# Larger bins and groups in the message stage of a graph network kernel

## The diff under test

Bins have 96 nodes for 80, groups 768 nodes and 768 edges for 640. A group still has 8 bins in two halves; there are 66 groups for 79. The products of six tiles of edge features don't fit in one PSUM bank of 512, so the sixth goes into the bank of the edge features, and TensorE waits for VectorE's last addition before it overwrites that bank. VectorE's addition for the gathered rows takes two instructions. y has one buffer in place of two, and its load is issued behind those of the edge rows. VectorE scales y behind the first addition to the loaded rows and the accumulation of squares, no longer ahead of them. The squares lie in a buffer that is shared with other stages. The finish stage takes two banks for a group, in a ring of three groups for six.

```diff
-GE = 5 * P
+GE = 6 * P
-BIN = 80
-BINS = N // BIN
+BIN = 96
+BINS = -(-N // BIN)
-BIN_SHIFT, BIN_MUL, BIN_SHIFT2 = 4, 3277, 14
+BIN_SHIFT, BIN_MUL, BIN_SHIFT2 = 5, 683, 11
...
-        y = sb("y", [P, 2, WP2, C])
-        sq, acc = sb("sq", [P, HALF, C]), sb("acc", [P, HALF, C])
+        y = sb("y", [P, WP2, C])
+        sq, acc = v.squares, sb("acc", [P, HALF, C])
...
-                def load_q_y(i, u):
+                def load_q(i, u):
                     g = number(i, u)
                     sp_wait(q_mm, 2 * (g - 1))
...
-                    sp_wait(y_done, g - 1)
+
+                def load_y(i, u):
+                    g = number(i, u)
+                    sp_wait(y_done, g)
...
                 def step(i):
-                    for u in groups(i):
+                    for u in range(U):
                         if exists(*at(i, u, 1)):
-                            load_q_y(*at(i, u, 1))
+                            load_q(*at(i, u, 1))
                         if exists(*at(i, u, LEAD2 - 1)):
                             edge_loads(*at(i, u, LEAD2))
                         if exists(*at(i, u, 2)):
                             load_rows(*at(i, u, 2))
+                        if exists(*at(i, u, 1)):
+                            load_y(*at(i, u, 1))
...
-                    rows = got[:, u % R, :, 0:C]
-                    dve.tensor_tensor(rows, rows, ps_f[:, 0:WP2 * C].rearrange("p (k c) -> p k c", k=WP2), ALU.add).then_inc(rows_ready, 1)
+                    rows, rest = got[:, u % R, 0:FIRST, 0:C], got[:, u % R, FIRST:WP2, 0:C]
+                    dve.tensor_tensor(rows, rows, ps_f[:, 0:FIRST * C].rearrange("p (k c) -> p k c", k=FIRST), ALU.add)
+                    dve.tensor_tensor(rest, rest, ps_ef[:, EXTRA:EXTRA + (WP2 - FIRST) * C].rearrange("p (k c) -> p k c", c=C), ALU.add
+                                      ).then_inc(rows_ready, 1)
...
                             finish_rows(*at(i, u, LEAD2 - 1))
-                        scale_y(i, u)
                         add_q(i, u, 0)
                         if not is_first(i, u):
                             accumulate(*at(i, u, -1), 1)
+                        scale_y(i, u)
                         add_y(i, u)
...
                     if part == 0:
                         wait(pe, ea_in[r], 16 * (times(i, u, R) + 1))
+                        wait(pe, rows_ready, j)
...
-                        m = pe.matmul(ps_f[:, k * C:k * C + WIDE], ef[:, k * P:(k + 1) * P], v.w_ef[:, :], start=True, stop=True)
+                        if k < FIRST:
+                            m = pe.matmul(ps_f[:, k * C:k * C + WIDE], ef[:, k * P:(k + 1) * P], v.w_ef[:, :], start=True, stop=True)
+                        else:
+                            c = EXTRA + (k - FIRST) * C
+                            m = pe.matmul(ps_ef[:, c:c + C], ef[:, k * P:(k + 1) * P], v.w_ef[:, 0:C], start=True, stop=True)
...
-    BANKS = 6
+    BANKS = 3
+    PER = WP2 // 2
...
-                        wait(pe, fin_ready, g - U + 1)
+                        wait(pe, fin_ready, g - BANKS + 1)
```

More of the change, by code:

```diff
@@ L115, in program @@
         rows4 = keep("rows4", [P, 4 * C])
-        shared = keep("shared", [P, NODE_GROUPS * 3 * W])
-        kept = shared[:, :].rearrange("p (g k) -> p g k", k=3 * W)
+        shared = keep("shared", [P, 2 * EDGE_GROUPS * T + HALF * C])
+        kept = shared[:, 0:NODE_GROUPS * 3 * W].rearrange("p (g k) -> p g k", k=3 * W)
         tiles = EDGE_GROUPS * T
         src3, dst_f = shared[:, 0:tiles].bitcast(I32), shared[:, tiles:2 * tiles]
+        squares = shared[:, 2 * tiles:2 * tiles + HALF * C].rearrange("p (w c) -> p w c", c=C)
         grams = keep("grams", [C, 2, A1])
@@ L132, in program @@
         v.ea_n = ea_t
-        v.s_sum = s_sum
+        v.s_sum, v.squares = s_sum, squares
         v.bin_starts, v.src3, v.dst_f = bin_starts, src3, dst_f
@@ L1759, in message_phase @@
     STEPS = GROUPS // U
-    assert GROUPS == STEPS * U + 1
+    assert GROUPS == STEPS * U
     NB1 = BIN + 1
@@ L1766, in message_phase @@
     NODES = A1
-    HW = BW * NB1 + A1 - NB1
+    HW = BW * NB1
+    FIRST = 5
+    EXTRA = CUT * P
+    assert NODES == NB1 and FIRST * C + WIDE - C <= 512 and EXTRA + (WP2 - FIRST) * C <= 512
     with ExitStack() as st:
@@ L1794, in message_phase @@
         gathered, rows_stored = ([sem(f"{n}{r}") for r in range(R)] for n in ("gathered", "rows_stored"))
-        q_in, y_in = ([sem(f"{n}{u}") for u in range(2)] for n in ("q_in", "y_in"))
+        q_in = [sem(f"q_in{u}") for u in range(2)]
+        y_in = sem("y_in")
         s_stored = sem("s_stored")
@@ L1822, in pipe @@
                 body(i)
-            for i in range(STEPS - 2, STEPS + 1):
+            for i in range(STEPS - 2, STEPS):
                 body(i)
-        def groups(i):
-            return range(1 if is_last(i, STEPS + 1) else U)
         def is_first(i, u):
@@ L1833, in is_end @@
         def is_end(i, u):
-            return is_last(i, STEPS + 1)
+            return is_last(i, STEPS) and u == U - 1
         with nc.Block() as block:
@@ L1854, in load_q_y @@
                                  ).then_inc(q_in[u % 2], 16)
-                    sp_wait(y_done, g - 1)
+                def load_y(i, u):
+                    g = number(i, u)
+                    sp_wait(y_done, g)
                     k = NWIN - WP2 * (GROUPS - 1) if is_end(i, u) else WP2
-                    sp.dma_start(y[:, u % 2, 0:k, :], v.pqy_tab[bass.ds(g * GE, k * P), 2 * C:3 * C].rearrange("(w p) c -> p w c", p=P)
-                                 ).then_inc(y_in[u % 2], 16)
+                    sp.dma_start(y[:, 0:k, :], v.pqy_tab[bass.ds(g * GE, k * P), 2 * C:3 * C].rearrange("(w p) c -> p w c", p=P)
+                                 ).then_inc(y_in, 16)
                 def load_rows(i, u):
@@ L1867, in load_rows @@
                     if not exists(*need):
-                        need = (STEPS, 0)
+                        need = (STEPS - 1, U - 1)
                     for a in (at(*need, -d) for d in range(R)):
@@ L1886, in _ @@
                     if u == LEAD2 - 2:
-                        load_q_y(0, 0)
+                        load_q(0, 0)
+                        load_y(0, 0)
                         load_rows(0, 0)
@@ L1977, in scale_y @@
                     k = NWIN - WP2 * (GROUPS - 1) if is_end(i, u) else WP2
-                    wait(dve, y_in[u % 2], 16 * (times(i, u, 2) + 1))
-                    dve.tensor_tensor(y[:, u % 2, 0:k, :], y[:, u % 2, 0:k, :], v.rows4[:, 0:C].unsqueeze(1).to_broadcast([P, k, C]),
+                    wait(dve, y_in, 16 * (number(i, u) + 1))
+                    dve.tensor_tensor(y[:, 0:k, :], y[:, 0:k, :], v.rows4[:, 0:C].unsqueeze(1).to_broadcast([P, k, C]),
                                       ALU.mult).then_inc(y_scaled, 1)
@@ L1986, in add_y @@
                     wait(dve, y_scaled, g + 1)
-                    dve.tensor_tensor(x1, x1, y[:, u % 2, 0:k, :].rearrange("p w c -> p (w c)"), ALU.add).then_inc(y_done, 1)
+                    dve.tensor_tensor(x1, x1, y[:, 0:k, :].rearrange("p w c -> p (w c)"), ALU.add).then_inc(y_done, 1)
                 for u in range(LEAD2 - 1):
@@ L2011, in _ @@
                 pipe(dve, step)
-                accumulate(STEPS, 0, 1)
+                accumulate(STEPS - 1, U - 1, 1)
                 dve.wait_ge(acc_done, 2 * GROUPS)
@@ L2093, in _ @@
                 pipe(pe, step)
-                aggregate(STEPS, 0, 1)
+                aggregate(STEPS - 1, U - 1, 1)
                 pe.wait_ge(tail, 1)
@@ L2176, in _ @@
                 pipe(act, step)
-                take_sums(STEPS, 0, 1)
-                store_sums(STEPS, 0)
-                square(STEPS, 0, 1)
+                take_sums(STEPS - 1, U - 1, 1)
+                store_sums(STEPS - 1, U - 1)
+                square(STEPS - 1, U - 1, 1)
                 act.wait_ge(s_stored, 16 * GROUPS)
@@ L2188, in finish_phase @@
     STEPS = GROUPS // U
-    BANKS = 6
+    BANKS = 3
+    PER = WP2 // 2
+    assert GROUPS == STEPS * U and PER * C + P - C <= 512
     FW = P
@@ L2201, in finish_phase @@
         ps_w = st.enter_context(nc.psum_tensor("ps_wfin", [P, 512], F32))
-        ps_o = st.enter_context(nc.psum_tensor("ps_ofin", [P, BANKS * 512], F32))
+        ps_o = st.enter_context(nc.psum_tensor("ps_ofin", [P, BANKS * 2 * 512], F32))
         sums_in = [sem(f"sums_in{u}") for u in range(U)]
@@ L2210, in pipe, with is_end, windows, bank @@
             body(0)
-            with engine.Fori(1, STEPS) as i:
+            with engine.Fori(1, STEPS - 1) as i:
                 body(i)
[L2213 to L2219, removed]
+            body(STEPS - 1)
+        def is_end(i, u):
+            return is_last(i, STEPS) and u == U - 1
+        def windows(i, u):
+            return K_END if is_end(i, u) else WP2
+        def bank(u, w):
+            return (u % BANKS) * 1024 + w // PER * 512 + w % PER * C
         with nc.Block() as block:
@@ L2243, in step @@
                 def step(i):
```

(23 more changed lines are left out.)

## The computation

```python
h = relu(layernorm(x))
x = x + segment_mean(h[src], dst)            # layer 0
h = relu(layernorm(x))
# layer 1; mlp = relu(h @ W + b), then batch norm over the rows
node_feat = mlp(h, W_node)
edge_feat = mlp(edge_attr, W_edge)           # edge_attr: 50000 x 4
message = mlp(concat([h[src], h[dst], edge_feat], axis=1), W_msg)
x = x + segment_sum(message, dst) + node_feat
```

## Where the time went without the edit

| what | value |
|---|---|
| median of the runs | 1847.32 us |
| the profiled execution | 1857.3 us, span 1855.8 us |
| TensorE busy over the span | 1475.4 us (80%) |
| VectorE, ScalarE, GpSimd busy | 65%, 51%, 46% |
| message groups | 79 |
| loads of edge rows (one for each bin) | 632 of 49.0 KB |
| per group: store of edge rows, q, y, sums | 245, 240, 240, 280 KB |
| gathers of p rows, message stage | 395 |

### Profiler output for the unedited kernel

How to read it: one execution, slowest core, us unless ns; L and a number is a source line. 1 busy time by engine, 2 the same in 40 slices (tenths; PEclk the granted TensorE clock), 3 DMA queues, 4 the chain that set the end, 5 groups by cost and what they waited for, 6 DMA issues and landing times. The chain is left out here.

```text
span 1855.8 us, 39689 instructions
## 1 busy us (share of the span) xinstructions
PE 1475.4 (80%) x8932; PEld 1116.1 (60%) x8932; DVE 1197.2 (65%) x4365; ACT 947.3 (51%) x2319; POOL 847.8 (46%) x809
## 2 busy tenths in 40 slices
PE   0798861887787777887788599899899999997793
PEld 0333211666676666666666377677777777776793
DVE  3863863878878878777866255566666666665451
ACT  0353552666656666666655145556556566555000
POOL 7653455444443444434400466566666666650000
PEclk9955555899979999889989578999999999989897
DMA  9121224666666666666764288899899999997999
GB/s 51 41 54 29 56 71 111 192 185 201 197 171 202 190 197 200 195 178 190 191 171 142 65 179 199 197 214 211 204 212 213 211 207 213 212 204 149 283 360 268
DMA packets 520407, 325.42 MB, mean 175 GB/s; under 512 B 387804, under 2 KB 489180, under 8 KB 520337
## 3 DMA queue, kind: packets, MB, share of 16 engines
q1 hardware_dynamic: 377070, 217.03, 46.3%
q10 hardware_dynamic: 117826, 68.51, 13.2%
q0 software_dynamic: 25440, 39.13, 11.1%
HBM read 184.29 MB, written 140.19 MB: 175 GB/s over the span
## 5 line engine op out<-in xcount | busy, mean ns | idle before, releaser
L1908 POOL DMA_INDIRECT gotmq<-pqy_tab,shared x395 | 403.1, 1020 | 336.8 <-DMA edge_rows<-gotmq 134.9
L1516 POOL DMA_INDIRECT gotmp<-in_x,src4mp x264 | 280.8, 1064 | 355.5 <-DMA edge_rows<-gotmp 279.1
L1666 PE MATMUL ps_omp<-w_cat,htmp 97*128 97x288 f32 x784 | 240.6, 455 | 68.5 <-ACT htmp L1719 68.5
L1666 PEld LDWEIGHTS ps_omp<-w_cat,htmp 97*128 97x128 f32 x784 | 153.9, 206 | 132.6 <-ACT htmp L1719 74.4
L1647 PEld LDWEIGHTS ps_aggmp<-ermp,hotmp 96*128 96x128 f32 x1568 | 204.9, 204 | 47.2 <-issue 34.3
L1647 PE MATMUL ps_aggmp<-ermp,hotmp 96*128 96x97 f32 x1568 | 202.2, 285 | 34.2 <-DVE hotmp L1572 34.1
L2058 PE MATMUL ps_qmq<-qmq,hot_tmq 128*128 128x128 f32 x1264 | 188.2, 293 | 40.7 <-ACT hot_tmq L2120 36.3
L317 POOL DMA_INDIRECT gots<-in_x,x x136 | 160.2, 1178 | 131.0 <-DMA edge_rows<-gots 88.1
L2058 PEld LDWEIGHTS ps_qmq<-qmq,hot_tmq 128*128 128x128 f32 x1264 | 157.8, 196 | 103.2 <-ACT hot_tmq L2120 89.4
L1974 DVE TENSOR_TENSOR accmq<-accmq,sqmq 128x384 f32<-128x384 f32 x158 | 88.2, 558 | 122.2 <-ACT sqmq L2132 120.8
L2107 ACT ACTIVATE efmq<-ps_efmq,cols 96x384 f32<-96x384 f32 (+1 forms) x158 | 82.0, 519 | 164.4 <-PE ps_efmq L2030 164.4
(11 more groups left out here) (196 smaller groups left out, 2557.5 us busy)
## 6 DMA issues: line engine op xcount, KB each, us to landing
pqy_tab<-pqymp SPq DMA_DIRECT2D x98, 576.0 KB, 3.6
ermq<-edge_rows SPq DMA_DIRECT2D x632, 49.0 KB
ermp<-edge_rows SPq DMA_DIRECT2D x392, 73.5 KB
st_tab<-s_tmq ACTq DMA_DIRECT2D x79, 280.0 KB
s_tfin<-st_tab SPq DMA_DIRECT2D x79, 280.0 KB, 5.5
edge_rows<-gotmq ACTq DMA_DIRECT2D x79, 245.0 KB, 5.5
qmq<-pqy_tab SPq DMA_DIRECT2D x79, 240.0 KB
ymq<-pqy_tab SPq DMA_DIRECT2D x78, 240.0 KB
```

The lines of the kernel that those rows point to most:

```text
L1516: pool.indirect_dma_start(got[:, c, k, 0:C], None, v.x[:, :], bass.IndirectOffsetOnAxis(ap=src4[:, tile:tile + 1], axis=0)).then_inc(gathe ...
L1666: m = pe.matmul(ps_o[:, w * 512:w * 512 + 3 * C], ht[:, u % H, w * P:(w + 1) * P], v.w_cat[:, :], start=True, stop=True)
L1908: pool.indirect_dma_start(got[:, j % R, k, 0:C], None, p_rows[:, :], bass.IndirectOffsetOnAxis(ap=v.src3[:, c:c + 1], axis=0)).then_inc(ga ...
```

## Timing with the edit

The kernel now needs 3.5% less time.

The changed kernel takes 1783.88 us, the median of 4 runs (1770.79 to 1793.09); the kernel before took 1845.62 us in the 4 runs that it is compared with. The ratio is 0.9648 with a 95% interval from 0.9565 to 0.9731: 3.5% faster. Some executions of a kernel take over 1.5% longer than its fastest, at a lower granted TensorE clock; all ratios leave these out.

A forecast was written before the change was run, and what follows sets the result against it. TensorE and the DMA engines were taken as close limits of the message stage; DMA at 0.96 share gave 8.8 us a group, 66 groups 581 us against 632 us, 51 us less: 1797 us, range 1770 to 1830.

The forecast's parts named there:

- The direction and the cause: Whole kernel: faster by over 1% with chance 0.82, as 66 groups replace 79 and per-bin work falls from 632 to 528.
- the time of a group: Message stage: a group was taken at 8.8 us, so 66 x 8.8 = 581 us against 632 us.
- the forecast's sum: Message stage 51 us less, finish within 3 us; predicted 1797 us in all.
- SyncE's sequence would no longer be a limit: Message stage: eight issues in 4.0 us, at most 4 us around them, stay per group and no longer limit it.
- the DMA term: Message stage: 7.36 us of DMA time per group becomes 8.5 us at a full share, 8.8 us at 0.96.
- TensorE's sum: Message stage: busy 7.3 us a group becomes 7.8 us with sixth tile and wider feature; with idle 0.7 us, 8.5 us.
- A partial wait of VectorE: Message stage: VectorE partly waits for y, single-buffered and loaded late, where it waited 1.2 us a group for edge rows.
- The forecast's strongest way to a slower kernel: Message stage: y's landing, scaling and addition in series with eight issues, 10 us a group, about 1875 us; slower overall 0.10.
- The finish: Finish stage: moves the same bytes and stays within 3 us.
- A bin of over 128 edges: Message stage: such a bin would send the run down the scattered path; unpriced; slower overall 0.10.

## Looking back

### Why the prediction was right

The forecast was 1797 us within 1770 to 1830; 1783.88 us was measured. The direction and the cause held. One term, the time of a group, was too large, and the number came as close as 13 us partly by luck: the message stage fell by 83.4 us where 51 us had been forecast, and the traces give 16.6 us back in places for which the forecast's sum had nothing (5.9 us ahead of the stage, 8.5 us in its run-in, 2.2 us in the finish).

- **The main cause: a group costs almost the same with 20% more nodes and edges, and there are 66 for 79.** Undisturbed, a group took 7.77 us before (shown by the kernel before with all but three of the edge attribute loads left out, whose beat was an even 7.77 us) and takes 8.31 us now. On average over groups at full granted clock it is 7.72 us in that kernel and 8.27 us in the changed one: 79 x 7.72 = 610 us against 66 x 8.27 = 546 us, 64 us of the 83 us by which the message stage shrank, from 637.0 to 553.6 us. (End to end that kernel's stage took 608.4 us.) The matmuls that turn, expand and aggregate go by bins, eight a group as before. The beat grew by 0.54 us; 0.48 us of it stands in one stretch of TensorE's timeline, from the second edge feature to the next mask (1.81 to 2.29 us), which holds the sixth tile and the wider feature. The forecast had added 0.49 us of TensorE for them. That these two make the 0.54 us is read from the timelines; no run took them out.
- **SyncE's late loads.** It was said that SyncE's sequence would no longer be a limit. That holds. Before, between 1200 and 1600 us, SyncE waited for nothing and its sequence took 8.01 us a group on average (7.43 to 8.98 us, 4.0 us of it the eight issues for the edge rows), longer than the beat of 7.77 us; now it waits 25.6 us there for free buffers. Before, VectorE waited 60.4 us in 400 us for edge rows and the groups were uneven (quartiles 7.48 and 8.52 us); after, it didn't wait for them and the quartiles are 8.30 and 8.34 us. At full clock a group took 7.93 us on average in both traces of the kernel before and 7.72 us with the attribute loads left out: some 17 us of the gain by the traces. In whole times this part wasn't seen, and why not is open: with the attribute loads left out the kernel before stayed at 0.9989 of its time (0.9943 to 1.0035).
- **The step that missed: the DMA term.** The forecast let the DMA engines, at a busy share of 0.96, put a group at 8.8 us where TensorE's sum gave 8.5 us. The stage took 8.39 us a group, run-out included, 27 us less over 66 groups. The share rose to 1.03 while the bytes per second rose from 211 to 230 GB/s, and between 1200 and 1600 us no engine waited for a load but VectorE, 9.5 us for y; GpSimd's wait for the stores of edge rows fell from 82.4 to 13.1 us. With two matmuls added to each group of the changed kernel the beat rose from 8.31 to 8.53 us and the share fell to 0.99, so the DMA engines alone had not set the 8.31 us. No run cut bytes in the changed kernel. And in the kernel before, y's load cut from five tiles to one took the share from 0.91 to 0.79 and the time only to 0.9942 (0.9900 to 0.9984). The Trainium skill says in "Perfetto Trace Analysis", section "Identifying the Most-Contended Engine", that the occupancy of the DMA engines misleads, because there are 16 of them, and that one should go by the use of the memory's bandwidth. That the share misleads, these numbers bear out; no run here shows the memory's own limit. The same section says that the busy time of matmuls doesn't tell how close TensorE is to its limit. That agrees: TensorE was busy for 0.93 of the window, and 0.58 us of added matmuls in each group made the beat only 0.22 us longer (8.31 to 8.53 us), as TensorE shares the loop with ScalarE's copies: its wait for them fell from 22.9 to 13.0 us in 400 us.
- **The single buffer of y.** A partial wait of VectorE was forecast: it is 9.5 us in 400 us, 9 of 47 times. With the scaling of y put back ahead of the first addition VectorE waited 70.5 us, so the new place of the scaling is what keeps the wait small. What that is worth in time isn't shown: groups at full clock took 8.38 us on average for 8.27 us, and the ratios of the whole times overlap (0.9731 and 0.9648 of the kernel before). The forecast's strongest way to a slower kernel was y's landing in series with the eight issues, at 10 us a group. It did not come about as a rule, but it shows in three of the 66 groups, which took 12.1 to 12.8 us. In each, VectorE began to scale y 6.0 to 8.2 us after the load's issue, for 4.2 us in the median group, and stood 5.0 to 5.5 us waiting for it; ScalarE and TensorE then waited for VectorE. Together they cost some 12 us. The first of them:

```profile
1157.37 0.76 DVE L1988 TENSOR_TENSOR ymq<-ymq,rows 128x576 f32<-128x576 f32 x1 [5.55 <-DMA ymq<-pqy_tab]
```

  Why y was late in just these is open.
- **What the forecast left out.** The new wait of TensorE before it overwrites the shared bank makes the run-in serial. Before, the edge features of the next group ran beside VectorE's addition, 5.8 us a group at half the granted clock (1.2 GHz); after, they follow it, 7.6 us a group. Of these 1.8 us TensorE's wait is 0.96 us; the wider second feature and the sixth tile, at half clock, are the rest. Five groups of it make about the 8.5 us by which the run-in grew (38.3 to 46.8 us). In the steady stage TensorE shows no wait for the addition. Here are those rows of the run-in, before (TensorE's next feature starts at 1057.25, VectorE's addition at 1057.36):

```profile
1051.47 1.59 PE L2030 MATMUL ps_efmq<-eamq,w_e 32*96 32x384 f32 x2
...
1057.25 1.59 PE L2030 MATMUL ps_efmq<-eamq,w_e 32*96 32x384 f32 x2
1057.36 0.66 DVE L1937 TENSOR_TENSOR gotmq<-gotmq,ps_fmq 128x480 f32<-128x480 f32 x1 [5.04 <-PE ps_fmq L2039]
```

  and after, where the feature waits for both parts of the addition:

```profile
1066.29 0.66 DVE L1944 TENSOR_TENSOR gotmq<-gotmq,ps_fmq 128x480 f32<-128x480 f32 x1 [6.68 <-PE ps_efmq L2053]
1066.86 0.25 DVE L1945 TENSOR_TENSOR gotmq<-gotmq,ps_efmq 128x96 f32<-128x96 f32 x1
...
1067.21 1.56 PE L2040 MATMUL ps_efmq<-eamq,w_e 32*96 32x384 f32 x2 [0.96 <-issue]
```

- **The finish** was to stay within 3 us; it went from 144.6 to 146.8 us. Its chain is another one, though: before, it went back and forth between the loads of the sums and the matmuls (DMA 3% and PE 3% of the span), now it is matmuls alone (PE 5%).
- **A bin of over 128 edges** didn't occur; the trace shows the same path as before.
- **Ahead of the stage:** the gathers of the message stage began 5.9 us later in the profile of the changed kernel, though the change touches the stages ahead only by their place in memory. Over eight traces this start goes with the granted clock from 310 us to it: 1018.7 us at 0.96, 1023.7 at 0.95, 1025.0 at 0.94, 1033.6 and 1035.9 at 0.92 (the kernel before and its variants); 1041.8 at 0.91, and 1055.7 and 1059.4 at 0.88 (the changed kernel and its variants). All hold the same 3530 matmul instructions there, busy between 554.8 and 602.8 us. Here is that stretch before and after (length; busy time of TensorE, its weight loads, VectorE, ScalarE and GpSimd; then clock, DMA share, GB/s):

```profile
310.00:1035.00 725.00, 577.48 (x3530) 475.36 (x3530) 548.01 (x2766) 446.96 (x1115) 280.84 (x264) 0.92 0.64 184
```

```profile
310.00:1041.00 731.00, 583.37 (x3530) 480.84 (x3530) 547.61 (x2765) 446.37 (x1115) 274.25 (x263) 0.91 0.62 182
```

  So the lost time goes with a lower clock, at which TensorE needs longer for the same instructions. Why the clock was lower there in the three traces with the change is open. Together with the run-in and the finish it is why 83 us in the stage left 67 us in the traced spans; the medians differ by 62 us.

### What to carry to other kernels

Where a stage pays for pieces (instructions, issues, loads of a fixed count per group) and hardly for their size, count the pieces that a larger tile leaves out, find the part of a group that grows with its size, and multiply by the new number of groups. Here the forecast growth was 0.49 us a group and the measured one 0.54 us. Before a DMA share is used as a ceiling, look for an engine that waits for data: without such a wait a share near 1 cost nothing here. A wait that a steady loop hides can still lie bare in the run-in, so work out that stretch separately. And when two traces differ ahead of the stage that was changed, compare their granted clocks there before looking for a cause in the edit.

### What the runs showed of the hardware

The DMA share passed 1 (1.03 over 400 us) with the kernel running in an even beat, so a share of 1 is no ceiling. 0.58 us of added matmuls in each group made the undisturbed beat 0.22 to 0.24 us longer in both kernels, though TensorE was busy for 0.92 of the window and more without them. A sequence of issues only slightly longer than the beat (8.01 us on average against 7.77 us) doesn't shift all groups evenly: single groups took up to 10.7 us, half of them under 7.83 us. And the same 3530 matmul instructions ahead of the message stage took 554.8 us of TensorE's time at a mean granted clock of 0.96 and 600.4 us at 0.88, and the message stage began 41 us later.
